# Zeroing the next region of the edge sums on ScalarE, behind its copy, instead of on TensorE

### What does this kernel compute?

```
q, k, v = (x @ W + b).reshape(n, 8, 32)
ep = ef @ We + be
scores = einsum('ehd,ehd->eh', q[dst], k[src] + ep[:, None, :]) * scale * ew[:, None]
m  = segment_max(scores, dst)
ex = exp(scores - m[dst])
s  = segment_sum(ex, dst)
out = segment_sum(ex / s[dst] * v[src], dst)
```

### What does the change do?

In the loop of the adds the product with zeros on TensorE is taken out. Behind each flush ScalarE writes zeros to the next region, with a second activation from the tile of zeros, and the semaphore `flushed` is raised by that second activation instead of by the copy. The three products with zeros ahead of the loop stay.

```
 def add(g, n0, n1):
     ...
     flushed.wait(pe, g, n)
-    nc.tensor.matmul(pacc[:, bass.ds(r[1], VP)], zb[:, 0:P], zb[:], start=True, stop=False, skip_group_check=True)
     nc.tensor.matmul(pacc[:, bass.ds(r[0], VP)], M[:, g[1] % 2, n, :], kv(g, h)[:, j, 0:VP], start=False, stop=False,
                      skip_group_check=True).then_inc(added.sem, 1)
     ...
 def flush(g, n):
     ...
     flushed.wait(act, g, n)
     added.wait(act, g, n)
-    nc.scalar.activation(accf[:, bass.ds(r[3], VP)], pacc[:, bass.ds(r[2], VP)], ACT.Copy).then_inc(flushed.sem, 1)
+    nc.scalar.activation(accf[:, bass.ds(r[3], VP)], pacc[:, bass.ds(r[2], VP)], ACT.Copy)
+    nc.scalar.activation(pacc[:, bass.ds(r[1], VP)], zb[:], ACT.Copy).then_inc(flushed.sem, 1)
```

### Where does the old version spend its time?

The page is one execution under the profiler, slowest core; times in us unless marked ns, Lnnn a source line. Parts: engine busy times, 40 slices in busy tenths (PEclk is TensorE's granted clock), DMA queues, the critical chain, the costliest instruction groups (busy, mean ns, idle before and its releaser), DMA issues. The chain is left out here.

```text
span 9794.3 us, 159719 instructions
## 1 busy us (share of the span) xinstructions
PE 7896.6 (81%) x45913; PEld 5519.3 (56%) x45913; DVE 6610.0 (67%) x11200; ACT 2384.0 (24%) x5038; POOL 3186.8 (33%) x2986
## 2 busy tenths in 40 slices
PE   4288759999999979677875788888888888778595
PEld 3144448888888856325653455555555555556363
DVE  5346657777777953797764788888888888733222
ACT  3024311111111012113431233333333333222121
POOL 0400025555555620000000455555555555400202
PEclk7699869999999989899997899999999999999797
DMA  1100011111111120000003555555555555600222
GB/s 52 35 3 0 0 28 27 27 27 27 29 29 27 24 45 31 33 0 1 0 8 128 155 168 167 166 166 167 166 168 165 167 166 167 160 36 0 98 75 78
DMA packets 520339, 738.64 MB, mean 75 GB/s; under 512 B 170261, under 2 KB 374023, under 8 KB 518715
## 3 DMA queue, kind: packets, MB, share of 16 engines
q0 software_dynamic: 177856, 476.11, 17.9%
q1 hardware_dynamic: 342395, 261.45, 9.0%
HBM read 656.66 MB, written 81.72 MB: 75 GB/s over the span
## 5 line engine op out<-in xcount | busy, mean ns | idle before, releaser
L2451 POOL DMA_INDIRECT kept_XT<-ktable,edge_coli x1248 | 1307.5, 1048 | 1046.6 <-PE edge_pacc L2575 706.9
L1320 PE MATMUL gate_sums<-gate_pick,gate_wide 128*120 128x350 bf16 x9216 | 1407.5, 312 | 115.8 <-DVE gate_wide L1256 115.8
L1144 POOL DMA_INDIRECT gate_gs<-gate_stable,gate_idx x1024 | 1161.4, 1134 | 957.6 <-DVE gate_idx L1208 667.0
L1320 PEld LDWEIGHTS gate_sums<-gate_pick,gate_wide 128*120 128x120 bf16 x9216 | 1215.7, 133 | 284.7 <-issue 131.0
L2542 PE MATMUL edge_pq<-kept_X,edge_MT 128*128 x3312 | 964.3, 424 | 66.5 <-issue 33.1
L2575 PE MATMUL edge_pacc<-kept_XT,edge_M 128*128 128x264 f32 x2448 | 916.8, 461 | 0.0
L2652 ACT ACTIVATE sums_acc<-edge_pacc x1632 | 638.5, 391 | 1131.0 <-PE edge_pacc L2575 1105.8
L2542 PEld LDWEIGHTS edge_pq<-kept_X,edge_MT 128*128 128x128 f32 x3312 | 513.0, 192 | 486.2 <-issue 476.2
L2574 PE MATMUL edge_pacc<-edge_zb 128*128 128x264 bf16 x1632 | 486.7, 298 | 191.2 <-DVE kept_XT L2771 181.7
L2451 POOL DMA_INDIRECT edge_rest<-ktable,edge_coli x416 | 446.8, 1074 | 309.4 <-PE edge_pacc L2575 194.6
L2574 PEld LDWEIGHTS edge_pacc<-edge_zb 128*128 128x128 bf16 x1632 | 161.9, 99 | 647.8 <-issue 641.5
(11 more groups left out here) (575 smaller groups left out, 13815.0 us busy)
## 6 DMA issues: line engine op xcount, KB each, us to landing
edge_attr<-in_edge_attr SPq DMA_DIRECT2D x1664, 32.0 KB
gate_row<-gate_rows SPq DMA_DIRECT2D x130, 256.0 KB
edge_mask<-step_mask SPq DMA_DIRECT2D x824, 28.2 KB
kept_XT<-ktable,edge_coli POOLq DMA_INDIRECT x1248
gate_gs<-gate_stable,gate_idx POOLq DMA_INDIRECT x1024
kept_XT<-in_L_ffn_w SPq DMA_DIRECT2D x16, 1024.0 KB, 9.4
early_experts<-gate_y SPq DMA_DIRECT2D x49, 256.0 KB, 2.2
moe_ey<-early_experts SPq DMA_DIRECT2D x14, 896.0 KB, 6.7
```

The lines of the kernel that those rows point to most:

```text
L1144: nc.gpsimd.indirect_dma_start(gs[:, g[1] % 2, u, :], None, stable, bass.IndirectOffsetOnAxis(ap=idx[:, g[1] % 2, u:u + 1], axis=0)).then_ ...
L1320: last = nc.tensor.matmul(sums[0:RW, c, 0:RB], wide[:, g[1] % 2, r, u, :], pick[:, g[1] % 2, u, c * RB:(c + 1) * RB], start=False, stop=False)
L2451: nc.gpsimd.indirect_dma_start(kv(g, h)[:, n % HG, H1:], None, ktable, bass.IndirectOffsetOnAxis(ap=coli[:, g[1] % 2, n:n + 1], axis=0)).t ...
```

### How long did it take before?

| what | value |
|---|---|
| median of three runs | 9803.3 us (9803.19 to 9812.32) |
| profiled execution, its own time | 9795.94 us |
| profiled execution, its span | 9794.3 us |
| mean granted TensorE clock | 0.926 |
| TensorE matmul busy | 7896.6 us (81%) |
| VectorE busy | 6610.0 us (67%) |
| ScalarE busy | 2384.0 us (24%) |
| GpSimd busy | 3186.8 us (33%) |

### What did the forecast say?

TensorE's own order was taken to bound the edge loop. Per group 0.17 + 0.17 + 0.33 - 0.1 = 0.57 us, times 102 groups 58 us, taken as 45 us after absorption: 9848 us, range 9790 to 9885.

### Faster or slower?

The kernel now needs 0.87% more time.

The changed kernel takes 9886.9 us (median; 9883.26 to 9898.09) against 9803.24 us: slower by 0.87%, ratio 1.0087 with a 95% interval of 1.0072 to 1.0102. The time is outside the forecast range by 2 us, and the loss of 84 us is almost twice the 45 us forecast.

What follows compares the result with a forecast made beforehand.

Steps and rivals of the forecast that it cites:

- forecast range: Whole kernel: a time of 9790 to 9885 us, around the predicted 9848 us.
- the 45 us forecast: Whole kernel: slower by 45 us, taken from a sum of 58 us because some is absorbed.
- TensorE's order bounds the loop: Edge loop: TensorE's own order sets the time; 1632 products with zeros had only 191.2 us idle before them.
- a loop between TensorE and ScalarE inside a run of four adds: Run of four adds: add, flush and the add after next set the pace; the flush starts 0.19 us after an add.
- the flush grows from 0.39 to 0.68 us: ScalarE's flush: two activations of 0.39 us overlapping by 0.10 us take 0.68 us instead of 0.39.
- the third and fourth run lose 0.17 us: Third and fourth run of adds in a group: the longer flush costs each about 0.17 us.
- The second run was put at 0.33 us: Second run of adds: its first flush waits for another copy, so nothing is saved at the start; loss 0.33 us.
- some would be absorbed: Edge loop: where TensorE waits for others anyway, part of the 58 us disappears, leaving 45 us.
- at the lower clock the first run of adds saves about 0.1 us: First run of adds: at the lower clock a product with zeros costs TensorE about 0.2; about 0.1 us saved on average.
- strongest way to the other side: Flush: second activation overlaps more or is cheaper, growth under 0.1 us; 50 to 100 us faster, near 9735; chance of faster 0.17.

### Why was the prediction wrong?

The loss has two causes, measured apart. ScalarE's longer hand-off, less what TensorE saves by the product, costs 0.36 us a group, 36 us in all. A TensorE clock that stays at 1.2 GHz for 6.8 instead of 3.4 us in 50 of 101 groups costs 49 us (a group took 30.73 us on average and 30.25 us without a low stretch, times 101). The first was forecast and the second was not. In the table a group is the mean over 101, and the low clock is that of the profiled execution.

| kernel | time us | group us | low clock in the loop us | groups with over 3.4 us low |
|---|---|---|---|---|
| before: product with zeros, single copy | 9803 | 29.89 | 245 | 2 |
| product out, single copy | 9845 | 30.31 | 528 | 66 |
| product kept, second activation added, to a spare tile | 9895 | 30.73 | 40 | 1 |
| the change: product out, second activation | 9887 | 30.73 | 361 | 50 |
| the change and idle products in the first run | 9854 | 30.31 | 235 | 1 |
| product out, single copy, idle products | 9742 | 29.28 | 187 | 2 |

Point by point:

- That TensorE's order bounds the loop, with a loop between TensorE and ScalarE inside a run of four adds: right for three runs of four; the first run of a group ends in a wait for VectorE.
- That the flush grows from 0.39 to 0.68 us by an overlap of 0.10 us: right, 0.67 us.
- That the third and fourth run lose 0.17 us: right, 0.15 us each in groups without a low stretch (2.92 to 3.07 and 3.07 to 3.22 us). The second run was put at 0.33 us and lost 0.20 (2.97 to 3.17). The forecast's own steps give 0.29 us where nothing is saved at the start (an end at 3.27 against 2.98), not 0.33; of the rest, 0.05 us is that a second flush starts 0.14 us behind the first and not 0.19. Behind the fourth run 0.14 us came back, in the query product that ends in a wait (1.31 to 1.17 us).
- That some would be absorbed, so that the hand-off costs 45 us in place of 58: near, since this cause alone measured 36 us.
- That at the lower clock the first run of adds saves about 0.1 us: this step failed, in size and in sign: in place of 0.1 us saved, 0.49 us a group was lost on average (49 us over 101 groups). It took the length of the low stretch as given. The first run ends in a wait for VectorE: in groups without a low stretch it took 3.90 us before, 3.91 us after, and 3.91 us with the product out and the short hand-off. In groups with 3.4 us of low clock it took 3.98 us before, so 0.07 us at most could be won there. What the removal did was to leave TensorE with less to do at the moment when the clock fell: behind a wait of 1.7 to 1.9 us for VectorE's weighing, 69 of the 70 low stretches that began in the loop of the kernel before did so between 0.4 us ahead of the first add and 1.5 us after its start. The clock then stayed low over the query products, which do bound the loop: in the 50 groups with 6.8 us the first run took 4.14 us and the query products 2.96 us, against 3.91 and 2.15 us in the 45 groups with none. With the product out and the short hand-off the same 6.8 us began later, in the median 0.9 us after the start of the first add and not 0.2 us ahead of it; more of it lay over the query products (3.57 us), and it cost 1.7 us a time and not 1.0.

TensorE's timeline in the changed kernel, first in a group without a low stretch, then in the next group, which has one of 6.8 us (x4 is two adds, x8 is four):

```profile
6523.32 1.31 PE L2574 MATMUL edge_pacc<-kept_XT,edge_M 128*128 128x264 f32 x4 [1.83 <-DVE kept_XT L2771]
6525.03 1.52 PE L2574 MATMUL edge_pacc<-kept_XT,edge_M 128*128 128x264 f32 x4 [0.40 <-ACT edge_pacc L2652]
6527.23 2.35 PE L2542 MATMUL edge_pq<-kept_X,edge_MT 128*128 x8 [0.68 <-DVE kept_XT L2715]
```

```profile
6553.68 4.37 PE L2574 MATMUL edge_pacc<-kept_XT,edge_M 128*128 128x264 f32 x8 [1.90 <-DVE kept_XT L2771]
6557.84 3.03 PE L2542 MATMUL edge_pq<-kept_X,edge_MT 128*128 x8
6560.71 0.60 PE L2529 MATMUL edge_pmt<-kept_ident,edge_M 128*128 128x128 f32 x4
```

In the upper group the adds end early and TensorE waits 0.68 us for VectorE, so faster adds buy nothing. In the lower one the adds eat that wait and the queries take 3.03 us instead of 2.35; from the first add to the transposes behind the queries it is 7.03 us (6553.68 to 6560.71) against 6.1 us (6523.32 to 6529.42).

That the missing products are the reason, and not the waits, is what three runs show. With the product removed and nothing added, so that the waits are as short as before, 66 groups have the long low stretch; that kernel leaves the sums wrong. With two idle products of 120 columns ahead of each of the first four adds, the changed kernel, which keeps its longer waits, falls from 9886.9 to 9853.5 us and has one such group. With the product removed, nothing on ScalarE and the same idle products it is two groups and 9741.6 us. The executions that were not traced agree in their mean clock: 0.917 to 0.919 for the change, 0.910 to 0.911 for the removal, 0.923 to 0.929 with idle products.

How the idle products work is shown less sharply. They also start earlier than the adds did, so that the wait ahead of the group's first product went from 1.82 to 1.64 us, and no run parts this from the work that they are. The length of the wait alone is not the reason for the long stretches: it was 1.83 us on average both with the product removed (66 groups) and with the product kept and the second activation added (one group, in the traced execution).

The Trainium skill, in "TensorE: Matmul & The Clock Gate", section "HAM oscillation — how this bites in real kernels", describes a loop in which a wait of 3 to 5 us for a DMA in every turn makes each turn start at the low clock. This trace agrees in part: before, the wait was 1.7 to 1.9 us, and the clock fell at the start of 69 of 101 groups and not of each. The runs add that how long it stayed low depended here on the work that follows.

The forecast's strongest way to the other side was a cheaper second activation. It did not occur: the flush grew by 0.28 us and not by under 0.1. Removing the product was indeed worth 0.65 us a group without the low clock (29.85 to 29.20), and the second activation cost 1.05 us (29.20 to 30.25).

One thing stays open. With the product kept and the second activation added, the profiled execution had only 40 us of low clock in the loop and a mean clock of 0.934, while its other three had 0.919 to 0.927 at about the same time (9885.9 to 9899.6 us). By these means they had some 140 to 300 us more of low clock somewhere in the program (an estimate: twice the difference of the means, times the span). They were not traced, so it is not shown whether it lay in the loop, or whether stretches of 6.8 us were among it; in the traced one a stretch of 3.4 us cost 0.47 us. So that run prices the hand-off, and that the waits do not lengthen the low stretches rests on the other runs.

### What carries over to other kernels?

Work on an engine that waits is not always free to remove: where TensorE comes out of a stall, look at the granted clock of the stretch behind it, and ask what stands between the stall and the next product that bounds the loop. Moving a task to an idle engine is paid at the hand-off; what counts is whether it lies between the semaphore's two ends, not how idle the engine is. Before counting a saving in a stretch, find the wait that ends it: here one run of adds in four could give back 0.07 us at most.

### What did the hardware show that was not expected?

- Less work on TensorE gave a lower clock and a longer time: 9845.3 us at a mean clock of 0.910 to 0.911 with the product gone, against 9803.0 us at 0.923 to 0.927, and 9741.6 us at 0.925 to 0.929 with eight idle products a group put in.
- Two activations in a row started 0.28 to 0.29 us apart though each is 0.39 us long, while an activation behind a semaphore of the same engine started 0.14 to 0.19 us after the end of the one before.
- Writing 264 columns of zeros from the same tile took ScalarE 388 ns into PSUM and 415 ns into SBUF. The Trainium skill, in "ScalarE: Activation LUTs", section "Step-by-step: what each stage is for", calls PSUM the lower-latency port for an activation's destination; these two times agree.
